# Local causal attention, head of each layer: norm bound inside the multiplication, one rotation operation, and q and k ahead of v

## Chip, cores and metric

One Trainium2 chip, eight NeuronCores. Each core runs the same program on its own share of the batch (4 of 32 sequences, in two steps of two), with all the weights, and no core waits for another. The metric is the device time in microseconds of the slowest core.

## What is computed

The reference is a chain of four residual blocks: cross attention on a context of 77 tokens, a two-layer local causal transformer, an attention with convolved scores, and a gated channel mix. The change is in the local transformer. Per layer, cut to what matters:

```python
h = shift_token(x)                       # upper half of the features comes from the token before
q, k, v = split(h @ wqkv, 3)             # 8 heads of 64
l2norm = lambda t: t / clip(norm(t, axis=-1), 1e-12)
q, k = l2norm(q) * qs, l2norm(k) * ks
q = q * cos * scale + rotate_half(q) * sin * scale     # rotate_half: (-second half, first half)
k = k * cos / scale + rotate_half(k) * sin / scale
o = softmax(8 * q @ k.T, causal, window 128) @ v       # queries of 128 see their own and the preceding block
x = x + o @ wo
x = x + ffn(layernorm(shift_token(x)))
```

Depth is 2, the width 256, a sequence 256 tokens. A step holds two sequences, that is four token tiles t = 0 to 3 of 128 tokens (tiles 0 and 1 are sequence bb = 0, tiles 2 and 3 bb = 1).

## The kernel before

The program is unrolled: two steps s, in each of them the cross attention, two local layers l, and the rest. Every engine has its own hand-written order of instructions, and semaphores tie them: `full_of(key)` says that PE has filled a bank, other signals (`sq_ready`, `qn_ready`, `qb_ready`, ...) count finished operations. PE takes PSUM banks from rings: ring 0 is banks 0 to 5 in turn, ring 1 banks 6 and 7; a `take` waits until the last reader of that bank is done. An engine works strictly in its order, so an instruction that waits holds up all behind it.

The head of a local layer runs from the first product of q to the local softmax; it runs four times (in the text, heads one to four: layers 0 and 1 of step 0, layers 0 and 1 of step 1). A row r is q (even) or k (odd) of one token tile, 128 tokens by 512, eight rows in a head.

- PE: `qkv_tokens` (L570, L573) makes q, k and v of a tile, six products of 512 columns each (float32 values as a high and a low part), in the order q, k, v of tile 0, then of tiles 1, 2, 3. `to_features` turns the second sequence's tokens ahead of tile 1. `turn_qk(t)` (L825) transposes the finished q and k of a tile; turns 0 and 1 follow tiles 2 and 3, turn 2 the first `local_scores` (L918), turn 3 the first turned probabilities (L938). `keep_clock` (L526) adds dummy multiplications in front of a wait.
- ACT: the square of a row (L1302), the copy of v into V2 (L1307), the root of the sums (L1313), copies of turned q and k (L1291, L1294), then the exponentials (L1237) and copies of turned probabilities. For each tile: both squares, then v, then both roots. A table load stands between roots and exponentials.
- DVE: for row r + 2 the sum of squares (L1851) and its lower bound 1e-24 (the clamp, L1853); for row r + 1 the reciprocal of the root (L1859), the multiplication of the row out of PSUM by it (L1864, to `qn`), the multiplication by the cosines (L1869, to `qa`). For the last two rows also the addition of `qa` and `qb` (L1877). Then the local softmax (L1841): the first unit after row 6, the second after the addition of row 6.
- POOL: the multiplication of the swapped halves of `qn` by the sines (L2202, to `qb`), as two operations of 256 elements; for rows 0 to 5 the addition of `qa` and `qb` (L2208).

`sq`, `qn` and `qb` hold two rows each, `qa` four.

## Time and profile before

| | |
|---|---|
| median of 3 runs | 836.76 us (831.45 to 840.87) |
| profiled execution | 834.46 us |
| span of its slowest core (core 0) | 832.7 us |
| spans of the eight cores | 800.9 to 832.7 us |
| mean granted TensorE clock, core 0 | 0.889 |
| busy, core 0 | PE 90%, DVE 66%, ACT 53%, POOL 51% |

The busy shares are means over the span; the stages differ. A timeline lists instructions of one engine in order of time: start and length in us, engine, line, operation, output and inputs, and in brackets the idle time in front of it and what ended that. A granted clock of 1.00 is 2.4 GHz, 0.50 is 1.2 GHz.

### The profile page before, as it was taken

Reading aid. Unit: us, or ns where it says so; the run is one execution under the profiler, and the core shown is the slowest. Engines: PE = TensorE matmul, PEld = TensorE weight load, DVE = VectorE, ACT = ScalarE, POOL = GpSimd, SP = SyncE. Lnnn points to the kernel's source line nnn. Section 1 sums busy time; section 2 is a strip of 40 time slices with the busy share of each in tenths; the row PEclk is TensorE's granted clock in tenths of the full one; section 3 lists DMA queues with packets and bytes.
Section 4 is the critical chain, followed back from the end, with each engine's and each line's share of the span. In section 5 each row is a group of like instructions: output and inputs, shape, how many; then the busy total and the mean of one; then the engine's idle time right before and its main releaser. Section 6 shows DMA issues by size and latency. Waiting matters only on the chain.

```text
span 832.7 us, 14962 instructions; the slowest of 8 cores (800.9 to 832.7 us)
## 1 busy us (share of the span) xinstructions
PE 749.3 (90%) x5232; PEld 638.0 (77%) x5258; DVE 545.5 (66%) x1683; ACT 441.9 (53%) x993; POOL 425.1 (51%) x493
## 2 busy tenths in 40 slices
PE   5889899978789968999998998999989988999986
PEld 4668698866579757888786777899879986878765
DVE  3878755639745754687668978554775655667655
ACT  1544774334664433666564645846377443666572
POOL 4856643417622626676523848426664226667520
PEclk8888888869889987999999997888888998999999
DMA  7910202031103038675300002000400205786300
GB/s 161 292 29 1 77 1 77 1 104 44 63 1 73 1 74 239 182 154 125 78 14 11 17 1 76 1 2 1 134 1 1 52 27 106 142 182 133 80 14 25
DMA packets 68258, 58.16 MB, mean 70 GB/s; under 512 B 6344, under 2 KB 65112, under 8 KB 68184
## 3 DMA queue, kind: packets, MB, share of 16 engines
q1 hardware_dynamic: 68184, 57.21, 27.9%
q8 instruction: 42, 0.69, 0.3%
q14 instruction: 32, 0.26, 0.1%
HBM read 49.59 MB, written 7.61 MB: 69 GB/s over the span
## 4 chain that ended last, share of the span: by engine, by line
PE 32%; DVE 12%; issue 5%; ACT 2%; DMA 1%; POOL 1%; SPq 1%; POOLq 0%; DVEq 0%; ACTq 0%
PE bank L1094 8%; PE bank L954 3%; PE bank L586 2%; PE bank L1107 2%; PE bank L555 2%; PE bank L938 1%; DVE h_cols L1864 1%; PE bank L882 1%; PE bank L918 1%; DVE o_cols L1869 1%; PE bank L1073 1%; DMA qk_cols<-tap_rows 1%; PE bank L589 1%; PE bank L858 1%; DVE ss L1851 1%
## 5 line engine op out<-in xcount | busy, mean ns | idle before, releaser
L1094 PE MATMUL bank<-qk_cols,o_cols 128*128 128x129 f32 x1024 | 131.0, 282 | 5.8 <-DVE mx L2052 3.6
L1094 PEld LDWEIGHTS bank<-qk_cols,o_cols 128*128 128x128 f32 x1024 | 122.4, 195 | 11.9 <-issue 5.7
L1237 ACT ACTIVATE e_cols<-e_cols,mx 128x256 f32<-128x256 f32 (+1 forms) x256 | 107.6, 479 | 16.6 <-DVE mx L1841 15.5
L1243 ACT COPY e_cols<-bank 128x512 f32<-128x512 f32 (+1 forms) x144 | 83.6, 581 | 59.5 <-PE bank L938 24.4
L2242 POOL TENSOR_TENSOR o_cols<-h_cols 128x256 f32<-128x256 f32 x128 | 76.0, 614 | 72.3 <-remote 41.0
L2202 POOL TENSOR_TENSOR h_cols<-h_cols,rotl 128x256 f32<-128x256 f32 x64 | 61.9, 986 | 37.9 <-DVE h_cols L1864 35.7
L2044 DVE TENSOR_TENSOR e_cols<-bank,third 128x512 f32<-128x512 f32 x64 | 44.1, 690 | 55.9 <-ACT third L1439 55.9
L2243 POOL TENSOR_TENSOR o_cols<-h_cols 128x512 f32<-128x512 f32 x64 | 73.4, 1146 | 0.0
L2222 POOL TENSOR_TENSOR h_parts<-h_cols,o_parts 128x256 fp32r<-128x256 f32 x48 | 35.6, 751 | 73.5 <-ACT o_parts L1362 73.3
L2143 POOL TENSOR_TENSOR rstd<-rstd,half 128x2 f32<-128x2 f32 x20 | 14.0, 701 | 107.0 <-DVE rstd L1673 107.0
L2156 POOL TENSOR_TENSOR low_w<-raw_w,high_w 128x1408 fp32r<-128x1408 f32 (+1 forms) x16 | 40.0, 2499 | 51.4 <-ACT high_w L1212 51.4
L954 PEld LDWEIGHTS bank<-V,e_cols 128*128 128x128 f32 x384 | 53.8, 218 | 5.5 <-issue 3.8
L954 PE MATMUL bank<-V,e_cols 128*128 128x65 f32 x384 | 56.7, 300 | 0.0
L1438 ACT COPY third<-bank 128x256 f32<-128x256 f32 x64 | 23.8, 372 | 52.9 <-PE bank L1094 52.2
L1356 ACT ACTIVATE h_cols<-bank,w_b 128x256 f32<-128x256 f32 (+1 forms) x48 | 22.7, 473 | 52.8 <-PE bank L589 52.2
L2007 DVE TENSOR_TENSOR h_cols<-bank,keepT 128x512 f32<-128x512 f32 x64 | 43.8, 689 | 10.6 <-PE bank L1034 7.8
L586 PE MATMUL bank<-F_high,low_w 128*128 128x256 f32 x176 | 49.7, 303 | 0.3 <-DVE xin L1539 0.3
L2052 DVE CUSTOM_DVE_ANT_0 e_cols<-e_cols,bank 128x256 f32<-128x256 f32 x128 | 48.5, 416 | 0.7 <-DVE e_cols L2044 0.7
L586 PE MATMUL bank<-F_high,high_w 128*128 128x256 f32 x176 | 48.0, 293 | 0.0
L1937 DVE SCALAR_TENSOR_TENSOR h_cols<-bank,w_b,h_cols 128x256 f32<-128x256 f32 (+1 forms) x48 | 22.5, 478 | 32.9 <-ACT h_cols L1356 32.8
L570 PE MATMUL bank<-high_qkv,F_high 128*128 128x512 f32 x96 | 42.1, 438 | 2.1 <-DVE hctx L1574 1.3
L1731 DVE RECIPROCAL rz<-bank 128x4 f32<-128x4 f32 (+1 forms) x40 | 7.7, 193 | 54.7 <-PE bank L954 47.8
(294 smaller groups left out, 2009.9 us busy)
## 6 DMA issues: line engine op xcount, KB each, us to landing
qk_cols<-tap_rows SPq DMA_DIRECT2D x64, 260.0 KB, 4.4
raw_qkv<-in_L_ffn_wqkv SPq DMA_DIRECT2D x4, 1536.0 KB, 8.5
raw_w<-in_w1p SPq DMA_DIRECT2D x4, 1408.0 KB, 11.8
key_parts<-qk_parts SPq DMA_DIRECT2D x16, 256.0 KB, 5.8
qk_parts<-query_parts SPq DMA_DIRECT2D x26, 128.0 KB, 3.3
qk_parts<-key_parts SPq DMA_DIRECT2D x26, 128.0 KB, 3.8
raw_w<-in_w2p SPq DMA_DIRECT2D x4, 768.0 KB, 13.0
raw_wo<-in_L_ffn_wo SPq DMA_DIRECT2D x4, 512.0 KB, 7.1
```

The lines of the kernel that those rows point to most:

```text
L570: mm(b[:, 0:INNER], F_high[:, k, t // 2, cols[k]], w["qkv"][:, k, col:col + INNER], start=k == 0 and w is HIGH, stop=False)
L586: mm(out, w["w1"][:, k, cols], F_high[:, k, bb, 1:T + 1], start=k == 0 and w is LOW, stop=False)
L954: last = mm(zs[h // 4][:, (h % 4) * (HD2 + 1):(h % 4 + 1) * (HD2 + 1)], PT[:, (u - 1) % PR, blk * P:(blk + 1) * P], V2[:, kt, h, :], start ...
L1094: last = mm(b[:, lo:lo + P + 1], S4[:, (u + 1) % DR, n, jt, :], band[:, (u + 1) % BR, n, jt:jt + P + 1][:, ::-1], start=j == 0 and jt == 0 ...
L1237: last = f(e, e, ACT.Exp, bias=mx[:, u % ER, g:g + 1], scale=sign)
L1243: copy(PT[0:rows, u % PR, :], bank_of(key)[0:rows, :]).then_inc(probs_turned, 1)
L2007: tt(S0[:, n % SR, :, 1:T + 1], b[:, :].rearrange("p (j i) -> p j i", j=2), keepT[:], ALU.mult).then_inc(s0_ready, 1)
L2044: tt(e, wide(bank_of(("c3m", n))[:, 0:T], [P, 2, T], 1), third[:], ALU.add).then_inc(pq_ready, 1)
L2052: last = v.tensor_tensor_reduce(e[:, i, :], e[:, i, :], bank_of(("c3o", n))[:, i * T:(i + 1) * T], 1.0, HUGE, ALU.add, ALU.min, mx[:, n % ...
L2202: last = g.tensor_tensor(b4[:, :, lo:lo + HD2 // 2], q4[:, :, hi:hi + HD2 // 2], wide(rotl[:, l, t % 2, 2 * i + 1, lo:lo + HD2 // 2], [P, ...
L2242: g.tensor_tensor(S4[:, u % DR, n], after, middle, op)
L2243: last = g.tensor_tensor(S4[:, u % DR, 0:4:3].rearrange("p e j q -> p j q e"), kept[:, :, 0:T].rearrange("p j (q e) -> p j q e", e=2), kep ...
```

## The change

The clamp of the sums of squares is taken out, and with it the signal `ss_ready`; the multiplication out of PSUM becomes a `scalar_tensor_tensor` that first takes the minimum of the reciprocal norm and 1e12. POOL's two half operations become one of 512 elements, which reads `qn` with its halves in reversed order. PE makes q and k of tiles 0 and 1 first; v comes one tile or more behind, turns 0 and 1 stand between q and k of tiles 2 and 3, and v of tile 3 comes after turn 2. All turns use ring 1. ACT follows the same order, each root on its own close behind the sum it needs. The wait of PE for the last v copy moves behind the second pair of local scores, and ACT's copy of turn 2 moves ahead of the first exponentials, that of turn 3 from the third unit to the second.

```diff
@@ -423,7 +423,7 @@
-ss_sum, ss_ready = signal("ss_sum", DEPTH * NT * 2), signal("ss_ready", DEPTH * NT * 2)
+ss_sum = signal("ss_sum", DEPTH * NT * 2)
...
@@ -815,8 +815,8 @@
     def turn_qk(t):
         for i, k in enumerate(("qT", "kT")):
             n = l * 2 * NT + 2 * t + i
-            b = take((k, l, t), (qkT_ready, n), ring=int(t < 2))
-            keep_clock(b, ((0, 0), (0, 0), (2, 2), (3, 1))[t][i])
+            b = take((k, l, t), (qkT_ready, n), ring=1)
+            keep_clock(b, ((0, 0), (0, 0), (0, 1), (2, 1))[t][i])
             if i == 0:
                 pe.wait_ge(qr_ready, due(qr_ready, it, l * NT + t))
             else:
@@ -825,19 +825,27 @@
                 last = tp(b[:, hp * P:(hp + 1) * P], qa[:, n % 4, hp * P:(hp + 1) * P], ident[:])
             last.then_inc(full_of((k, l, t)), 1)
-    for t in range(NT):
-        if t == 1:
-            to_features(2 + 2 * l, y, 1, ring=1)
-        if t == 2:
-            upper_in(2 + 2 * l, 1)
-        for i, k in enumerate(("q2", "k2", "v2")):
-            reader = (v2_ready, l * NT + t) if i == 2 else (qn_ready, l * 2 * NT + 2 * t + i)
-            qkv_tokens((k, l, t), reader, i * INNER)
-        if t >= 2:
-            turn_qk(t - 2)
-        if s == 0 and l == 1 and t == 0:
-            context_logits()
-    pe.wait_ge(v2_ready, due(v2_ready, it, l * NT + NT - 1))
+    def tokens_of(i, t):
+        reader = (v2_ready, l * NT + t) if i == 2 else (qn_ready, l * 2 * NT + 2 * t + i)
+        qkv_tokens((("q2", "k2", "v2")[i], l, t), reader, i * INNER)
+    tokens_of(0, 0)
+    tokens_of(1, 0)
+    to_features(2 + 2 * l, y, 1, ring=1)
+    tokens_of(0, 1)
+    tokens_of(1, 1)
+    if s == 0 and l == 1:
+        context_logits()
+    tokens_of(2, 0)
+    upper_in(2 + 2 * l, 1)
+    tokens_of(0, 2)
+    turn_qk(0)
+    tokens_of(1, 2)
+    tokens_of(2, 1)
+    tokens_of(0, 3)
+    turn_qk(1)
+    tokens_of(1, 3)
+    tokens_of(2, 2)
     n = 3 + 2 * l
...
@@ -913,7 +921,7 @@
-                b = take(key, (e2_ready, l * len(LOCAL) + n + par), after=("v2", l, NT - 2 + par) if n == 0 else None) if i == 0 else bank_of(key)
+                b = take(key, (e2_ready, l * len(LOCAL) + n + par)) if i == 0 else bank_of(key)
...
@@ -922,7 +930,9 @@
     local_scores(0)
     turn_qk(NT - 2)
+    tokens_of(2, 3)
     local_scores(2)
+    pe.wait_ge(v2_ready, due(v2_ready, it, l * NT + NT - 1))
     for u in range(len(LOCAL) + 1):
...
@@ -1293,28 +1303,53 @@
         b = bank_of(("kT", l, t))
         copy(KT2[:, :, t * P:(t + 1) * P], b[:, :].rearrange("p (h t) -> p h t", h=4)).then_inc(qkT_ready, 1)
-    for t in range(NT):
-        for i, k in enumerate(("q2", "k2")):
-            act.wait_ge(full_of((k, l, t)), full_at((k, l, t), it))
-            b = bank_of((k, l, t))
-            if t >= 1:
-                act.wait_ge(ss_sum, due(ss_sum, it, l * 2 * NT + 2 * (t - 1) + i))
-            f(sq[:, i, :], b[:, :], ACT.Square).then_inc(sq_ready, 1)
+    def squares(n):
+        t, i = divmod(n, 2)
+        key = (("q2", "k2")[i], l, t)
+        act.wait_ge(full_of(key), full_at(key, it))
+        if t >= 1:
+            act.wait_ge(ss_sum, due(ss_sum, it, l * 2 * NT + n - 2))
+        f(sq[:, i, :], bank_of(key)[:, :], ACT.Square).then_inc(sq_ready, 1)
+    def norms(n):
+        t, i = divmod(n, 2)
+        act.wait_ge(ss_sum, due(ss_sum, it, l * 2 * NT + n))
+        if t >= 1:
+            act.wait_ge(qn_ready, due(qn_ready, it, l * 2 * NT + n - 2))
+        f(rr[:, i, :], ss[:, i, :], ACT.Sqrt).then_inc(nrm_ready, 1)
+    def local_values(t):
         if s == 0 and l == 0 and t == 0:
             act.wait_ge(ones2_set, 1)
         act.wait_ge(full_of(("v2", l, t)), full_at(("v2", l, t), it))
         b = bank_of(("v2", l, t))
         copy(V2[:, t, :, 0:HD2], b[:, :].rearrange("p (h d) -> p h d", h=H2)).then_inc(v2_ready, 1)
-        for i in range(2):
-            n = l * 2 * NT + 2 * t + i
-            act.wait_ge(ss_ready, due(ss_ready, it, n))
-            if t >= 1:
-                act.wait_ge(qn_ready, due(qn_ready, it, n - 2))
-            f(rr[:, i, :], ss[:, i, :], ACT.Sqrt).then_inc(nrm_ready, 1)
-        if t == 0:
-            features_high(2 + 2 * l, 1)
-        if t >= 2:
-            turn_qk(t - 2)
+    squares(0)
+    squares(1)
+    norms(0)
+    features_high(2 + 2 * l, 1)
+    squares(2)
+    norms(1)
+    squares(3)
+    local_values(0)
+    norms(2)
+    squares(4)
+    norms(3)
+    turn_qk(0)
+    squares(5)
+    norms(4)
+    local_values(1)
+    squares(6)
+    norms(5)
+    turn_qk(1)
+    squares(7)
+    norms(6)
+    local_values(2)
+    norms(7)
     ahead(ACT.Exp)
...
@@ -1323,14 +1358,16 @@
+    turn_qk(NT - 2)
+    local_values(3)
     for u in range(len(LOCAL) + 1):
         if u < len(LOCAL):
             heads = len(local_groups(LOCAL[u][0])[0][1])
             exponentials(u, l * len(LOCAL) + u, heads, 512 // heads, e2_ready, p2_ready, sign=-1.0)
         if u >= 1:
             turned(u - 1, ("t2", l, u - 1), P, pt2_ready)
-        if u in (0, 2):
-            turn_qk(NT - 2 + u // 2)
+        if u == 1:
+            turn_qk(NT - 1)
...
@@ -1849,8 +1886,6 @@
             v.tensor_reduce(ss[:, i, :], sq[:, i, :].rearrange("p (h d) -> p h d", h=H2), AX_X, ALU.add).then_inc(ss_sum, 1)
-            dve.wait_ge(ss_sum, own(ss_sum, it))
-            ts(ss[:, i, :], ss[:, i, :], 1e-24, None, ALU.max).then_inc(ss_ready, 1)
...
@@ -1861,7 +1896,7 @@
-            tt(q4, b[:, :].rearrange("p (h d) -> p h d", h=H2), wide(rr[:, i, :], [P, H2, HD2], 2), ALU.mult).then_inc(qn_ready, 1)
+            stt(q4, wide(rr[:, i, :], [P, H2, HD2], 2), 1e12, b[:, :].rearrange("p (h d) -> p h d", h=H2), ALU.min, ALU.mult).then_inc(qn_ready, 1)
...
@@ -2196,12 +2231,10 @@
             pool.wait_ge(qr_ready, due(qr_ready, it, l * NT + t - 1))
             pool.wait_ge(kr_ready, due(kr_ready, it, l * NT + t - 1))
-        q4 = qn[:, i, :].rearrange("p (h d) -> p h d", h=H2)
-        b4 = qb[:, i, :].rearrange("p (h d) -> p h d", h=H2)
-        for lo, hi in ((0, HD2 // 2), (HD2 // 2, 0)):
-            last = g.tensor_tensor(b4[:, :, lo:lo + HD2 // 2], q4[:, :, hi:hi + HD2 // 2],
-                                   wide(rotl[:, l, t % 2, 2 * i + 1, lo:lo + HD2 // 2], [P, H2, HD2 // 2], 1), ALU.mult)
-        last.then_inc(qb_ready, 1)
+        q4 = qn[:, i, :].rearrange("p (h a d) -> p h a d", h=H2, a=2)[:, :, ::-1, :]
+        b4 = qb[:, i, :].rearrange("p (h a d) -> p h a d", h=H2, a=2)
+        sines = rotl[:, l, t % 2, 2 * i + 1, :].rearrange("p (a d) -> p a d", a=2)
+        g.tensor_tensor(b4, q4, wide(sines, [P, H2, 2, HD2 // 2], 1), ALU.mult).then_inc(qb_ready, 1)
         pool.wait_ge(qb_ready, due(qb_ready, it, l * 2 * NT + r))
             pool.wait_ge(qa_ready, due(qa_ready, it, l * 2 * NT + r))
```

## Rows read from the trace of the kernel before

**Rows 1.** Timeline of PE, first head: start, us, engine, line, op, count [idle before]

```profile
65.40 0.69 PE L573 MATMUL bank<-high_qkv,e_parts 128*128 128x512 f32 x2
...
66.97 0.70 PE L573 MATMUL bank<-high_qkv,e_parts 128*128 128x512 f32 x2
...
90.43 0.75 PE L825 MATMUL bank<-w_ident,o_cols 128*128 128x128 f32 x4 [1.27 <-POOL o_cols L2208]
...
95.39 1.09 PE L526 MATMUL bank<-w_ident 128*128 128x128 f32 x6 [1.44 <-DVE mx L1841]
```

**Rows 2.** Timeline of POOL in the first head; same columns

```profile
77.62 1.86 POOL L2202 TENSOR_TENSOR h_cols<-h_cols,rotl 128x256 f32<-128x256 f32 x2
79.56 1.28 POOL L2208 TENSOR_TENSOR o_cols<-o_cols,h_cols 128x512 f32<-128x512 f32 x1
80.80 1.88 POOL L2202 TENSOR_TENSOR h_cols<-h_cols,rotl 128x256 f32<-128x256 f32 x2
```

**Rows 3.** Timeline of DVE in the first head; same columns

```profile
69.44 0.17 DVE L1853 TENSOR_SCALAR ss<-ss 128x8 f32<-128x8 f32 x1
70.14 0.20 DVE L1859 RECIPROCAL rr<-rr 128x8 f32<-128x8 f32 x1 [0.52 <-ACT rr L1313]
...
71.10 0.69 DVE L1869 TENSOR_TENSOR o_cols<-h_cols,rotl 128x512 f32<-128x512 f32 x1
...
77.19 1.02 DVE L1869 TENSOR_TENSOR o_cols<-h_cols,rotl 128x512 f32<-128x512 f32 x1
78.13 0.67 DVE L1851 TENSOR_REDUCE ss<-h_cols 128x8 f32<-128x512 f32 x1
78.83 0.68 DVE L1853 TENSOR_SCALAR ss<-ss 128x8 f32<-128x8 f32 x1
79.43 0.19 DVE L1859 RECIPROCAL rr<-rr 128x8 f32<-128x8 f32 x1
79.65 0.69 DVE L1864 TENSOR_TENSOR h_cols<-bank,rr 128x512 f32<-128x512 f32 x1
...
93.26 1.22 DVE L1877 TENSOR_TENSOR o_cols<-o_cols,h_cols 128x512 f32<-128x512 f32 x1
```

**Rows 4.** POOL's multiplication line L2202 alone: min/median/max ns of one

```profile
L2202 POOL TENSOR_TENSOR h_cols<-h_cols,rotl x64: 714/1172/1247, 71.1 to 613.5; 128x256 f32<-128x256 f32 x64
```

**Rows 5.** POOL groups with shapes apart: line, op, count | busy us, mean ns

```profile
L2243 POOL TENSOR_TENSOR o_cols<-h_cols 128x512 f32<-128x512 f32 x64 | 73.4, 1146 | 0.0
```

**Rows 6.** Timeline of ACT in the first head; columns as in the timelines above

```profile
69.34 0.59 ACT L1307 COPY V<-bank 128x512 f32<-128x512 f32 x1 [1.03 <-PE bank L573]
```

**Rows 7.** Timeline of DVE: first reciprocal of heads two, three and four

```profile
188.94 0.20 DVE L1859 RECIPROCAL rr<-rr 128x8 f32<-128x8 f32 x1 [0.66 <-ACT rr L1313]
...
491.08 0.20 DVE L1859 RECIPROCAL rr<-rr 128x8 f32<-128x8 f32 x1
...
589.79 0.20 DVE L1859 RECIPROCAL rr<-rr 128x8 f32<-128x8 f32 x1 [0.85 <-ACT rr L1313]
```

**Rows 8.** Timeline of POOL in heads two, three and four

```profile
194.19 1.94 POOL L2202 TENSOR_TENSOR h_cols<-h_cols,rotl 128x256 f32<-128x256 f32 x2 [0.94 <-DVE h_cols L1864]
...
211.33 1.85 POOL L2202 TENSOR_TENSOR h_cols<-h_cols,rotl 128x256 f32<-128x256 f32 x2
...
511.25 1.85 POOL L2202 TENSOR_TENSOR h_cols<-h_cols,rotl 128x256 f32<-128x256 f32 x2
...
609.97 1.85 POOL L2202 TENSOR_TENSOR h_cols<-h_cols,rotl 128x256 f32<-128x256 f32 x2
```

**Rows 9.** Timeline of PE in heads two, three and four

```profile
222.71 0.60 PE L938 MATMUL bank<-w_ident,e_cols 128*128 128x128 f32 x4
...
523.23 0.70 PE L938 MATMUL bank<-w_ident,e_cols 128*128 128x128 f32 x4
...
620.27 0.70 PE L938 MATMUL bank<-w_ident,e_cols 128*128 128x128 f32 x4
```

**Rows 10.** Busy time by window, second head: us, PE, PEld, DVE, ACT, POOL, PEclk, DMA

```profile
216.00:218.00 2.00, 1.61 (x7) 1.62 (x8) 2.00 (x14) 1.64 (x5) 0.06 (x1) 0.50 0.00 0
```

## The prediction

> **What bounds the kernel now.** First the page. PE is the busiest engine, but a share over the whole span does not say what sets the pace of the changed stage, the head of a local layer: q, k and v of four token tiles, the norm and rotation of eight rows (q and k of each tile), and their turning into QT2 and KT2. It runs four times, two layers in each of two steps. The timelines of PE, POOL and DVE come next, in those stretches.
>
> PE makes a product of 512 columns in 1.57 us (65.40 to 66.97 [rows 1]), twelve in a head, and is done with them early. Then it waits: 1.27 us for POOL's addition (the k half of turn 2), and 1.44 us for a bank that DVE still reads [rows 1]. The engine it waits for is POOL. Its period for one row is 80.80 − 77.62 = 3.18 us [rows 2]: two halves, 1.86, a gap of 0.08, the addition, 1.24 to the next start. No idle time stands in these lines. DVE runs in lockstep, and part of its time is no work of its own: the clamp L1853 takes 0.17 us at 69.44 and 0.68 at 78.83, where it ends at 79.51, just behind POOL's second half (77.62 + 1.86 = 79.48); the multiplication L1869 (77.19, 1.02 long) ends 0.6 us behind POOL's addition, which the next POOL start puts at 77.62 [rows 2, 3]. DVE waits for POOL twice a row, and POOL waits for DVE too: one half costs 0.71 us at best and 1.17 at the median [rows 4], so L1869 keeps POOL out for 1.86 − 2 × 0.714 = 0.43 us a row. So POOL with this block sets the pace, and the local softmax, which follows row 6 on DVE, starts with POOL's row 6 (211.33, 511.25, 609.97 in heads two, three and four [rows 8]).
>
> From there to the third turn of probabilities on PE it is 620.27 − 609.97 = 10.30 us in head four, but 222.71 − 211.33 = 11.38 in head two and 523.23 − 511.25 = 11.98 in head three [rows 8, 9]. In head two PE then ran at a granted 0.50, its 1.2 GHz level [rows 10], after its waits; I take head three for the same.
>
> **The change part by part.** *The rotation in one operation.* I take 1.28 us for 512 elements, what the addition of that size takes (79.56 [rows 2]); a four-dimensional read of 512 on POOL takes 1.15 [rows 5], the two halves without their waits 1.43 [rows 4]. No row shows a reversed middle dimension. With the 0.43 us for which L1869 keeps POOL out, the operation takes 1.71 instead of 1.86, and the period is 1.71 + 0.08 + 1.24 = 3.03. That is 0.15 a row; six rows stand ahead of row 6's start: 0.9 us a head, 3.6 in four. Bounds: with 1.15 us it is 0.28 a row, 6.7 in all; with 1.43 nothing; and if L1869 no longer met a POOL operation, the period is 1.28 + 0.08 + 1.24 = 2.60, which is 0.58 a row, 13.9 in all. I take 3.6, as POOL stays the slower engine: DVE needs 0.70 (78.13 to 78.83) for the reduction, 0.22 (79.43 to 79.65) for the reciprocal and 0.69 for the first multiplication [rows 3] before it asks for L1869 again. With 0.69 for that itself it is 2.3 us of work in a period of 3.03, so DVE waits and POOL does not.
>
> The row shows POOL kept out for 0.43 us of an L1869 that takes 0.69 alone (71.10 [rows 3]). The Trainium skill (SBUF — State Buffer, section "Who interferes with whom") says that a DVE instruction with two SBUF inputs contends with a GpSimd instruction that reads SBUF, and that whichever issues first keeps the shared ports for its whole instruction. Counted so, from the end of POOL's addition, POOL would lose all of L1869, the period would be about 3.3 us, and the rows would win nothing; that is a rival below.
>
> *The clamp.* DVE's step from L1853 to the reciprocal is 0.60 us [rows 3]. In the steady part it is a wait for POOL, so taking it away only gives DVE slack. It counts in two places. At the head's start it is 0.17 us on the way to the first reciprocal. In head two the clamp of row 2 held DVE until POOL's addition was over, and POOL then stood 0.94 us idle for row 1 [rows 8]: that idle time goes. The minimum moved into the first multiplication: a two-operation form over PSUM and SBUF instead of a one-operation form, 512 elements either way; no row has it, I take no change. If it cost 0.1 us more it would lie in DVE's slack but for two rows a head, under 1 us in all.
>
> *q and k ahead of v, on ACT too.* The first root now waited behind the copy of v of tile 0 (69.34, begun after 1.03 us of waiting [rows 6]); DVE's first reciprocal shows 0.52 us idle for it at 70.14 [rows 3], 0.66 at 188.94 and 0.85 at 589.79, none at 491.08 [rows 7]. With the clamps (0.17, and 0.09 more where the second was ahead of it too) the gain is 0.78, 0.83, 0.20 and 1.02: 2.8 us. What else is moved: PE turns the second sequence's features before q of tile 1, so in the first head it waits some 0.6 us for y; POOL needs rows 2 and 3 later than that, so nothing. Turn 0 stands ahead of k of tile 2, turn 1 ahead of k of tile 3: PE waits there for POOL's additions of rows 1 and 3, about 1 to 2 us each. From such an addition it is a turn (0.75), a product (1.57 [rows 1]), ACT's square, DVE's reduction and the steps to the first multiplication (under 1 us each), some 5 us, to the k row that POOL takes up three rows, about 9 us, later: covered. If that cover went, each turn would cost its excess.
>
> v of tile 3 now comes after turn 2, and ACT copies it ahead of the first exponentials: POOL's row 5 addition, some 1.6 us earlier than the 90.4 at which PE got it [rows 1], then turn, product and copy (0.75 + 1.57 + 0.59 [rows 1, 6]) end at about 91.7, and the first exponentials cannot begin sooner. They do not end the chain: the second ones do, and these follow softmax 1, which on DVE stands behind L1877 (to 94.48 [rows 3]). All turns use banks 6 and 7: the 1.44 us wait at 95.39 goes [rows 1]; the outputs of tile 0 then wait for ACT's copies of turn 3, moved one unit earlier for it. L1877 now waits for the whole last rotation and not for its first half: 1.28 − 0.71 = 0.57 us later against row 6's start. In head one PE's last long wait ends at 95.39 [rows 1], 0.9 us behind L1877, and from there PE's own products lead to the third turn; with that wait gone I leave the tail at 10.3. The bound is 0.57 lost a head, 2.3 in all. Four dummy multiplications fewer a head: PE is waiting there, nothing. SP's wait for v of tile 3 before it loads the next layer's qkv weights ends some 5 us later; their first reader is in the FFN, behind the whole attention: nothing, and 5 us a layer if that cover were gone.
>
> *The slow level.* The excess of two tails, 1.07 and 1.68, is 2.75 us. In the new tail v of tile 3 (1.6 us) fills the longest wait; I count it all as gained.
>
> Sum: 3.6 + 0.94 + 2.8 + 2.75 = 10.1 us. The profiled execution took 834.5 us (span 832.7), so 824.4; it lies 2.3 under the median of the runs shown, so on that footing 826.7.
>
> **The rivals.**
>
> (a) *L1869 no longer meets POOL.* 13.9 instead of 3.6 for the rows: 10.3 more, 816.4. For it: DVE gets slack. Against: POOL is never idle in rows 2, so a DVE operation that wants its port always finds it at work.
>
> (b) *POOL is kept out for the whole L1869.* The operation is then 1.28 + 0.69 = 1.97, the period 3.29, 0.11 worse: −2.6 instead of +3.6, 832.9. Against: the 0.43 above.
>
> (c) *PE falls to its slow level in the new waits.* PE now stands still 1 to 2 us at turns 0, 1 and 2; in head one waits of 1.27 and 1.44 us [rows 1] were followed by no slow tail, in heads two and three there was one. If every head has one such spell at the 1.68 us above, and none is recovered: 10.1 − 2.75 − 6.7 = 0.6, 836. For: two of four tails have it now. Against: products fill what lies between.
>
> (d) *Slower: the reversed read is dear on POOL.* If the operation takes 2.56 us (1.28 doubled), the period is 2.56 + 0.43 + 1.32 = 4.31, 1.13 a row worse: 27.1 lost against 6.5 won, 857.4. It decides from where the row loses 6.5 / 24 = 0.27 us: an operation of 1.7 us without waits. Against: rows 5, a four-dimensional read at 1.15.
>
> **How the numbers follow.** Forecast 0.52, own range 820 to 832; (a) 0.10, (b) 0.10, (c) 0.20, (d) 0.08. About 1% (8.4 us) is what a measurement of this kernel can tell from no change. Faster by more: 0.40 of the forecast and (a), 0.50. Slower by more: (d), 0.08. The rest 0.42: 0.12 of the forecast, (b) and (c). The range runs from (a), 816.4, to (c), 836: 816 to 836, which leaves out (d) and the outer edges of (a) and (c), under 0.2.
>
> **What would show it.** POOL: one rotation of 1.6 to 1.8 us a row in place of two, period near 3.03 (2.6 is (a), 3.3 (b), over 3.5 (d)). DVE: no L1853, L1869 longer, about 1.4 us, as it now does all the waiting. First reciprocals 0.2 to 1.0 us earlier; row 6 on POOL 1.7 to 2.7 earlier than now, counted from the head's first product; tails near 10.3 in all heads, granted clock never 0.50 there. I am wrong if POOL shows idle time between rows (then PE or ACT feeds too late), or if heads get shorter and the stages behind them longer.

## The result, and the profile after

The changed kernel took 812.79 us (median of 4 runs, 809.91 to 819.2) where the kernel before took 836.68 (831.45 to 840.87): ratio 0.970, interval 0.960 to 0.980. The forecast was 826.7, with a range of 816 to 836. Medians are of all runs; ratios, and whatever is called undisturbed below, leave out runs in which one die ran at a lower clock than the other.

Spans and clocks of some cores, first before, then after:

```profile
core 0: 832.7 us, clock 0.889
...
core 3: 800.9 us, clock 0.968
...
core 6: 825.3 us, clock 0.916
```

```profile
core 0: 792.2 us, clock 0.976
...
core 6: 808.1 us, clock 0.933
```

The slowest core was core 0, it is now core 6: 24.6 us less. The page's busy line for the new one:

```profile
PE 727.0 (90%) x5226; PEld 610.2 (76%) x5226; DVE 541.0 (67%) x1651; ACT 441.7 (55%) x993; POOL 419.3 (52%) x461
```

**The head.** POOL on core 6, first head, and one row of head two:

```profile
75.49 1.74 POOL L2237 TENSOR_TENSOR h_cols<-h_cols,rotl 128x512 f32<-128x512 f32 x1
77.31 1.28 POOL L2241 TENSOR_TENSOR o_cols<-o_cols,h_cols 128x512 f32<-128x512 f32 x1
78.55 1.74 POOL L2237 TENSOR_TENSOR h_cols<-h_cols,rotl 128x512 f32<-128x512 f32 x1
...
194.22 1.79 POOL L2237 TENSOR_TENSOR h_cols<-h_cols,rotl 128x512 f32<-128x512 f32 x1 [0.35 <-DVE h_cols L1899]
```

One rotation of 1.74 us a row stands where two halves took 1.86 [rows 2], and the period is 78.55 − 75.49 = 3.06 (3.18 before). All 32 rotations agree (min, median, max in ns):

```profile
L2237 POOL TENSOR_TENSOR h_cols<-h_cols,rotl x32: 1713/1740/1803, 69.3 to 589.4; 128x512 f32<-128x512 f32 x32
```

DVE in the same stretch, and its first reciprocals of heads two and four:

```profile
77.55 1.59 DVE L1904 TENSOR_TENSOR o_cols<-h_cols,rotl 128x512 f32<-128x512 f32 x1
79.06 0.67 DVE L1888 TENSOR_REDUCE ss<-h_cols 128x8 f32<-128x512 f32 x1
79.66 0.19 DVE L1894 RECIPROCAL rr<-rr 128x8 f32<-128x8 f32 x1
79.88 0.69 DVE L1899 SCALAR_TENSOR_TENSOR h_cols<-rr,bank 128x512 f32<-128x512 f32 x1
...
183.48 0.19 DVE L1894 RECIPROCAL rr<-rr 128x8 f32<-128x8 f32 x1
...
567.70 0.19 DVE L1894 RECIPROCAL rr<-rr 128x8 f32<-128x8 f32 x1
```

The clamp is gone, the folded minimum costs nothing (0.69, as L1864 in [rows 3]), and all of DVE's waiting is now in L1904 (old L1869): 1.59 us for an operation of 0.69. No reciprocal waits any more (0.66 and 0.85 in [rows 7]). PE's tail in the first head:

```profile
92.06 0.72 PE L948 MATMUL bank<-w_ident,e_cols 128*128 128x128 f32 x4 [0.67 <-ACT e_cols L1247]
92.60 0.71 PE L526 MATMUL bank<-w_ident 128*128 128x128 f32 x4
93.14 0.70 PE L825 MATMUL bank<-w_ident,o_cols 128*128 128x128 f32 x4
```

The 1.44 us of waiting for a bank in front of L526 [rows 1] are gone; in the heads that ran at 1.00, PE waits 0.37 to 0.39 us there, in front of L825, for DVE's addition.

**The sum, stretch by stretch.** I cut each head as the prediction did: *start* is from PE's first product to POOL's first rotation, *rows* from there to POOL's row 6, *tail* from row 6 to the third turn of probabilities. Differences of starts in the timelines, slowest core before (core 0) and after (core 6), us:

| head | start | rows | tail |
|---|---|---|---|
| one | 7.02 → 6.00 | 19.19 → 18.36 | 10.31 → 10.18 |
| two | 6.70 → 5.87 | 21.38 → 18.92 | 11.38 → 10.17 |
| three | 6.39 → 5.96 | 19.17 → 18.36 | 11.98 → 10.17 |
| four | 6.74 → 5.21 | 19.17 → 18.33 | 10.30 → 10.17 |
| gain | 3.8 (forecast 2.8) | 4.9 (3.6 + 0.94) | 3.3 (2.75) |

That is 12.0 where the sum had 10.1: each term within about 1 us. Measured to the first product of the outputs (L954, now L964), heads are 13.7 us shorter. The attention behind them, from there to its last output product, is another 8.4 shorter, on which the prediction had nothing: 27.0 → 27.2, 36.5 → 32.9, 27.0 → 24.6 and 27.0 → 24.6. The rest of the span gives 2.5. So the account is 13.7 + 8.4 + 2.5 = 24.6. Part of it is the clock: core 0 ran heads three and four at a granted clock of 0.81, core 6 at 1.00. By the medians of cores without that, heads are 10.3 us shorter (table of the experiments).

**Two things outside the sum.** First, the clock. Window rows (us, busy of PE, PEld, DVE, ACT, POOL, granted clock, DMA share, GB/s) around the start of the fourth head, before on core 0, after on core 6:

```profile
560.00:600.00 40.00, 40.00 (x249) 37.47 (x249) 22.46 (x53) 21.07 (x49) 25.34 (x26) 0.81 0.23 70
```

```profile
560.00:600.00 40.00, 34.29 (x222) 27.86 (x220) 31.11 (x80) 24.11 (x55) 25.71 (x18) 1.00 0.20 70
```

Before, core 0 ran at 0.81, between the two levels, from 23 to 186 us and again from 491 to 652, with short falls to 0.50 in between; core 1 likewise, cores 6 and 7 once, cores 2 to 5 never. After, cores 2 to 7 have one such stretch, in the first step, and cores 0 and 1 none. The attention alone shows the price: 27.0 to 27.2 us at 0.81, 23.9 before and 24.6 after at 1.00. The page "TensorE: Matmul & The Clock Gate" of the Trainium skill (section "Seeing it yourself") tells of a peak-current limiter that takes a whole die to 13/16 of the clock, 0.8125. These traces show that level, but in pairs of cores.

Second, the attention of head two. DVE, POOL and PE before, core 0:

```profile
225.54 3.22 DVE L1587 TENSOR_TENSOR hctx<-hctx,am 1x308 f32<-1x308 f32 x1
...
225.28 3.15 POOL L2156 TENSOR_TENSOR low_w<-raw_w,high_w 128x1408 fp32r<-128x1408 f32 x1 [3.73 <-ACT high_w L1212]
...
229.51 1.16 PE L526 MATMUL bank<-w_ident 128*128 128x128 f32 x8 [2.79 <-DVE mx L1841]
```

DVE's multiplication of one partition (the context weights) starts 0.26 us behind POOL's weight operation and ends 0.33 us behind it, 3.22 us for work of 0.47; PE waits 2.79 us for what DVE does next and falls to 0.50. On core 3 it started first and took 0.47. After, on core 6, DVE is 0.07 us ahead:

```profile
216.45 0.47 DVE L1624 TENSOR_TENSOR hctx<-hctx,am 1x308 f32<-1x308 f32 x1
...
216.52 3.43 POOL L2191 TENSOR_TENSOR low_w<-raw_w,high_w 128x1408 fp32r<-128x1408 f32 x1 [1.40 <-ACT high_w L1222]
```

Before, six of eight cores were held so (attention 36 to 44 us, the other two 30.6 and 32.2); after, none (31.3 to 32.9).

### The profile page after: what moved, and what is told of

The parts are those of the page before. It is cut to its first block, busy times and chain, and to the rows that moved or that the text cites. A ratio compares the mean times of both kernels' runs of the same rounds, so it can differ in the third digit from the quotient of the medians.

```text
span 808.1 us, 14861 instructions; the slowest of 8 cores (792.2 to 808.1 us)
## 1 busy us (share of the span) xinstructions
PE 727.0 (90%) x5226; PEld 610.2 (76%) x5226; DVE 541.0 (67%) x1651; ACT 441.7 (55%) x993; POOL 419.3 (52%) x461
## 4 chain that ended last, share of the span: by engine, by line
PE 28%; DVE 12%; issue 6%; ACT 5%; POOL 2%; POOLq 0%; DVEq 0%; ACTq 0%
PE bank L1104 9%; PE bank L1117 2%; PE bank L555 2%; ACT e_cols L1247 2%; PE bank L964 1%; PE bank L1083 1%; DVE h_cols L1899 1%; PE bank L586 1%; PE bank L1044 1%; DVE ss L1888 1%; PE bank L1108 1%; PE bank L866 1%; DVE xn L1717 1%; DVE mx L1776 1%; PE bank L712 1%
## 5 line engine op out<-in xcount | busy, mean ns | idle before, releaser
L1104 PEld LDWEIGHTS bank<-qk_cols,o_cols 128*128 128x128 f32 x1024 | 122.6, 195 | 10.5 <-issue 5.7
L1247 ACT ACTIVATE e_cols<-e_cols,mx 128x256 f32<-128x256 f32 (+1 forms) x256 | 107.6, 479 | 11.8 <-DVE mx L1878 10.3
L2275 POOL TENSOR_TENSOR o_cols<-h_cols 128x256 f32<-128x256 f32 x128 | 75.9, 614 | 71.9 <-PE bank L1108 65.7
L2237 POOL TENSOR_TENSOR h_cols<-h_cols,rotl 128x512 f32<-128x512 f32 x32 | 55.8, 1743 | 30.5 <-DVE h_cols L1899 30.5
L964 PEld LDWEIGHTS bank<-V,e_cols 128*128 128x128 f32 x384 | 48.6, 199 | 4.7 <-issue 3.2
L964 PE MATMUL bank<-V,e_cols 128*128 128x65 f32 x384 | 51.8, 282 | 0.0
L1972 DVE SCALAR_TENSOR_TENSOR h_cols<-bank,w_b,h_cols 128x256 f32<-128x256 f32 (+1 forms) x48 | 22.5, 477 | 31.4 <-ACT h_cols L1393 31.3
L1117 PE MATMUL bank<-w_ident,e_cols 128*128 128x128 f32 x256 | 39.3, 276 | 1.4 <-ACT e_cols L1253 1.4
## 6 DMA issues: line engine op xcount, KB each, us to landing
raw_w<-in_w2p SPq DMA_DIRECT2D x4, 768.0 KB, 12.7
```

The source lines that it names most:

```text
L964: last = mm(zs[h // 4][:, (h % 4) * (HD2 + 1):(h % 4 + 1) * (HD2 + 1)], PT[:, (u - 1) % PR, blk * P:(blk + 1) * P], V2[:, kt, h, :], start ...
L1104: last = mm(b[:, lo:lo + P + 1], S4[:, (u + 1) % DR, n, jt, :], band[:, (u + 1) % BR, n, jt:jt + P + 1][:, ::-1], start=j == 0 and jt == 0 ...
L1117: last = tp(b[:, (jt * 2 + i2) * P:(jt * 2 + i2 + 1) * P], E[:, (u - 1) % ER, i2 * T + jt * P:i2 * T + (jt + 1) * P], ident[:])
L1247: last = f(e, e, ACT.Exp, bias=mx[:, u % ER, g:g + 1], scale=sign)
L2237: g.tensor_tensor(b4, q4, wide(sines, [P, H2, 2, HD2 // 2], 1), ALU.mult).then_inc(qb_ready, 1)
L2275: g.tensor_tensor(S4[:, u % DR, n], after, middle, op)
```

## The experiments

They ran on six more chips (B to G; A is that of the result). What a chip does to the kernel before is part of the answer, so its undisturbed median is given each time. The second measure is free of the 0.81 stretches: the time from a head's first product to the last output product of its attention, median over the profiled cores that had under 16 us at 0.81 in it ("none": no such core). "Heads" is the sum of the four heads alone, to the first product of the outputs, and "held" the number of the eight cores on which DVE's one-partition multiplication took over 3 us in head two.

| kernel | head one | two | three | four | sum | heads | held |
|---|---|---|---|---|---|---|---|
| before | 58.7 | 75.1 | 58.0 | 59.3 | 251.1 | 141.8 | 6 |
| before again (e13) | 59.3 | 75.0 | 58.0 | 57.9 | 250.2 | 140.7 | 5 |
| e5 before, POOL behind | 59.9 | 68.4 | 58.6 | 59.7 | 246.6 | 142.8 | 0 |
| e1 one rotation | 60.4 | 76.6 | 61.3 | 61.1 | 259.4 | 149.5 | 7 |
| e2 bound | 59.8 | 79.6 | 59.2 | 59.9 | 258.5 | 143.3 | 8 |
| e7 both edits | 59.6 | 69.0 | 59.8 | 60.3 | 248.7 | 143.3 | 4 |
| e10 banks | 58.3 | 67.2 | 58.2 | 58.0 | 241.7 | 136.7 | 0 |
| e16 order | none | 68.1 | 60.1 | 59.4 | |  | 0 |
| e3 order, banks | 58.2 | 66.2 | 58.2 | 57.3 | 239.9 | 134.0 | 0 |
| e11 order, edits | 58.3 | 65.8 | 58.0 | 57.2 | 239.3 | 135.8 | 0 |
| e15 edits, banks | 58.0 | 65.7 | 58.0 | 57.7 | 239.4 | 134.3 | 0 |
| after | 57.5 | 64.7 | 57.5 | 56.8 | 236.5 | 131.5 | 0 |
| e19 after, POOL behind | 57.5 | 64.3 | 57.5 | 56.8 | 236.1 | 131.1 | 0 |

"Banks" is one piece of the new order: turns 2 and 3 in banks 6 and 7. Three more traces of the changed kernel (e6, e14, e18) give sums of 236.5 to 237.7 and heads of 131.1 to 131.5, so differences of a microsecond say nothing. Of the 14.6 us between before and after, 5.2 are the attention of head two (36.5 → 31.3), which is long where a core is held. With POOL behind in both kernels (e5, e19) the difference is 10.5.

### One part alone (chip B, before 813.7 us)

e1, the rotation only:

```diff
-for lo, hi in ((0, HD2 // 2), (HD2 // 2, 0)):
-    last = g.tensor_tensor(b4[:, :, lo:lo + HD2 // 2], q4[:, :, hi:hi + HD2 // 2], ...)
+g.tensor_tensor(b4, q4, wide(sines, [P, H2, 2, HD2 // 2], 1), ALU.mult).then_inc(qb_ready, 1)
```

> The kernel before with one part of the change: the two half rotations on POOL become one operation with swapped halves. By the forecast's first term: rotation 1.86 to 1.71 us, period of a row 3.18 to 3.03, six rows a head, so heads 0.9 us shorter each, 3.6 us in all, ratio about 0.996; the attention behind head two unchanged at 36 to 44 us on six cores. Rival (this part alone carries the gain, as POOL sets the pace of everything behind it): ratio 0.97 to 0.98, and heads shorter by 2 us or more.

827.7 us, ratio 1.017 (1.014 to 1.020): slower, against both theories. POOL and DVE in head three, core 2:

```profile
487.08 1.29 POOL L2206 TENSOR_TENSOR o_cols<-o_cols,h_cols 128x512 f32<-128x512 f32 x1
489.32 1.80 POOL L2202 TENSOR_TENSOR h_cols<-h_cols,rotl 128x512 f32<-128x512 f32 x1 [0.94 <-DVE h_cols L1864]
...
487.21 1.20 DVE L1853 TENSOR_SCALAR ss<-ss 128x8 f32<-128x8 f32 x1
...
507.53 1.76 DVE L1877 TENSOR_TENSOR o_cols<-o_cols,h_cols 128x512 f32<-128x512 f32 x1
...
510.20 1.65 PE L526 MATMUL bank<-w_ident 128*128 128x128 f32 x6 [0.88 <-DVE mx L1841]
```

The period does fall to 3.02 to 3.08, but the earlier addition now catches the clamp (1.20 us for 0.17), and POOL stands the 0.94 us of [rows 8] in this head too: rows 19.40, not 19.2. Then L1877 waits for the whole rotation, 1.76 where it took 1.22 [rows 3], and PE waits 0.88 us for the bank where the kernel before waited 0.34 on this core. Tails of this core are 11.7 to 12.7 us. The windows of this tail on core 2, in the kernel before and in e1 (the granted clock stands third from the end):

```profile
503.00:513.00 10.00, 8.27 (x53) 6.35 (x54) 7.34 (x35) 8.61 (x20) 6.30 (x6) 0.83 0.00 1
```

```profile
504.00:514.00 10.00, 7.58 (x34) 6.21 (x35) 8.04 (x35) 7.75 (x18) 5.03 (x4) 0.59 0.00 1
```

0.83 against 0.59 in the same stretch of the tail: in this head PE is at 0.50 for 10.2 us, in the kernel before for 3.4. The longer wait (from 509.32 to 510.20) is not what brings it there, as the clock falls ahead of it, behind waits for POOL and DVE:

```profile
504.70 0.66 PE L825 MATMUL bank<-w_ident,o_cols 128*128 128x128 f32 x4 [1.91 <-POOL o_cols L2206]
506.20 2.08 PE L918 MATMUL bank<-qk_cols 64*128 64x256 f32 x8 [0.84 <-DVE mx L1841]
```

```profile
506.00:508.00 2.00, 1.80 (x8) 1.27 (x8) 1.93 (x6) 1.97 (x7) 1.30 (x2) 0.50 0.00 0
```

On cores 1 and 4 the third head has the same waits (1.92, 0.84, 0.88 to 0.89), 3.4 us at 0.50 and a tail of 10.0. What makes a fall last stays open.

e2, the bound only:

```diff
-ts(ss[:, i, :], ss[:, i, :], 1e-24, None, ALU.max).then_inc(ss_ready, 1)
-tt(q4, b[:, :].rearrange(...), wide(rr[:, i, :], [P, H2, HD2], 2), ALU.mult).then_inc(qn_ready, 1)
+stt(q4, wide(rr[:, i, :], [P, H2, HD2], 2), 1e12, b[:, :].rearrange(...), ALU.min, ALU.mult).then_inc(qn_ready, 1)
```

> The kernel before with one part of the change: the bound on the norm folded into the multiplication, no operation of its own and no wait for it. By the forecast: 0.17 us at each head's start, 0.94 us of POOL's idle time in head two, the period of a row on POOL unchanged at 3.18 (DVE only gains slack): 1 to 2 us in all, ratio about 0.998. Rival (DVE is the pace after all): period below 3.1, heads 1 us or more shorter each, ratio 0.995 or less. Attention behind head two unchanged at 36 to 44 us on six cores, unless the shift of head two alone moves DVE's one-partition multiplication ahead of POOL's weight operation; then about 31 and ratio about 0.99.

823.0 us, ratio 1.012 (1.008 to 1.016). Rows of head two gain 1.6 us (21.36 → 19.78, core 2 each), the others nothing: slack, as forecast. But all eight cores are held in head two, whose attention is 41 to 44 us on the six cores without 0.81, and most tails there are 10.4 to 11.7. So most of the loss is the stall (median 43.5 where the kernel before has 36.5); the heads are 1.5 us longer, little outside the 140.7 to 142.8 of the kernel before and e5.

e3, the changed kernel with both edits undone, so the order and the banks:

> The changed kernel with the two other parts undone: POOL's rotation in two halves, and the bound as an operation of its own, so only the order (q and k ahead of v, turns between) is new. By the forecast: starts 2.5 us and the tails at the slow clock 2.75, about 5 us, ratio about 0.994. Theory now (PE no longer falls to its lower clock level in the tails, and less of the time behind head two): nearly no stretch at 0.50 in heads, at most two cores with one; 10 us or more, ratio 0.98 to 0.985. Rival (the stretches at 0.50 went because POOL is quicker): as many of them as before, ratio 0.994.

One undisturbed run, 804.5 us (before 813.7). Heads 33.6, 34.1, 33.6, 32.7 on every core, tails 9.64, head two's attention 31.3 to 32.9, and the median time at 0.50 in heads two and three is zero. Order and banks together do most of it; the edits add 2 to 3 us (239.9 → 236.5 to 237.7). Why no tail falls to 0.50 any more is argued, not shown: ahead of turn 2 PE waited 2.05 us for POOL's addition in the kernel before, and in 17 of the 22 heads whose tails ran free of 0.81 it fell to 0.50 in the tail; in e3 that wait is 0.8 to 1.0 us, in the changed kernel 0.7, and no tail falls in 64 heads. But five of the 22 had the same wait and no fall.

### Edits without the order (chip C, before 829.3)

e7 has the edits of e1 and e2 and the old order.

> The kernel before with the two edits in place (rotation in one operation, bound folded in) and the old order. Each of them alone was slower by 1.2 to 1.7%, with more stretches at 0.50 in the tails. By the forecast's terms: 3.6 for the rows, 0.94 and some 0.7 at the starts, 5 us, ratio 0.994. Theory now (without v of tile 3 in the tail PE falls to its lower level behind DVE's longer addition): tails 7 to 10 us at 0.50 in three or four heads of most cores, heads 36 us and longer, ratio 1.005 to 1.02. Rival (the two parts help only together): heads below 34, ratio below 0.995.

827.1 undisturbed, ratio 0.997 (0.993 to 1.001). Together they do shorten the rows (18.4 us, as in the changed kernel), so each needs the other; the tails (9.99, 9.99, 12.05 and 12.75 on core 0) give it back at 0.50.

### Which piece of the order

e10, the kernel before with the banks alone (chip D, before 815.1):

```diff
-b = take((k, l, t), (qkT_ready, n), ring=int(t < 2))
+b = take((k, l, t), (qkT_ready, n), ring=1)
...
-if u in (0, 2): turn_qk(NT - 2 + u // 2)      # ACT
+if u in (0, 1): turn_qk(NT - 2 + u)
```

> The kernel before with one piece of the new order alone: the turns of tiles 2 and 3 go to banks 6 and 7 as the others do (and ACT copies turn 3 one unit earlier, as the changed kernel does), so that PE no longer waits there for a bank that DVE's softmax still reads (1.44 us in head one, 0.3 to 0.9 in the traces of the parts). Theory (that wait, which stands last before PE falls to its lower level, makes the tails slow): stretches at 0.50 in the tails go, heads 33 to 34.5 us in place of 34 to 38, ratio 0.985 to 0.995. Rival (the early turns 0 and 1 and the early starts make the head): heads within 0.7 us of those of before, ratio 0.997 to 1.003.

807.9 us, ratio 0.990 (0.988 to 0.993). This one piece gives 9.4 of the 14.6 us. But 7.9 of that are in head two, where no core was held; by the heads alone it is 5.1 of 10.3. Its rows are as long as before (19.2), its tails 9.63 to 10.22; PE now waits 3.2 us ahead of turn 2 for ACT's copies of turn 1 (core 2, head one):

```profile
87.72 1.22 PE L526 MATMUL bank<-w_ident 128*128 128x128 f32 x4 [3.23 <-ACT qk_cols L1291]
```

Each of its 32 heads still has a fall to 0.50, most of 3.4 us, and most of these have a tail of 9.64.

e11, the changed kernel with the first of these lines undone:

> The changed kernel with this one piece undone: turns 2 and 3 in the ring of six banks again. Theory: PE waits there for DVE's softmax again, 0.3 to 1.5 us, and falls to 0.50 in tails; heads 34 to 36 in place of 32 to 33, median core 4 to 8 us slower than the changed kernel on cores without a stretch at 0.81; the 0.7 us by which the attention of the changed kernel is longer (24.6 against 23.9) goes. Rival: heads within 0.5 us of the changed kernel, and the attention 0.7 us shorter, so 2 to 3 us faster than it.

804.8 us, 0.987 (0.984 to 0.990). Between the two: heads 0.9 to 1.3 us longer, attention 0.5 shorter, 2.8 us lost in all. e15 (edits and banks, old order) and e16 (order alone, old banks), on chip E, before 826.0 in its three undisturbed runs:

> The kernel before with both edits in place and the new banks of turns 2 and 3, but the old order of q, k and v. Theory (a wait for a bank behind the longer addition on DVE was what made the edits useless alone): heads 33 to 34 us, less than those of the banks alone (33.6, 35.9, 33.6, 33.5), head two near 34.5, ratio 0.985 to 0.99. Rival (the order is needed): heads 35 us or more, ratio above 0.993.

> The changed kernel with both edits undone and turns 2 and 3 in the ring of six banks again, so that only the order of q, k, v and the early turns is new. Theory (order and banks each fill the same wait; either is enough): heads 34 to 35 us, 1 us above the order with the new banks (33.6, 34.1, 33.6, 32.7), ratio 0.988 to 0.993. Rival (order without the banks gives nothing): heads 35 to 38 with stretches at 0.50 in the tails, ratio 0.997 or above.

818.1 and 819.7 us, both 0.993 (0.987 to 0.998). By the table each pair of the three pieces (order, banks, edits) reaches 239.3 to 239.9, all three 236.5. By the heads alone, where the stall plays no part, only the banks pay by themselves (141.8 → 136.7). The edits alone gain nothing (143.3), nor does the order alone (107.1 in heads two to four, 107.0 before); yet order and edits together reach 135.8. So the gains of the pieces don't add, in either direction.

e8 puts v of tile 3 ahead of the first scores again, and ACT's copy of it (not shown) ahead of the load of the exponential:

```diff
+tokens_of(2, 3)
 local_scores(0)
 turn_qk(NT - 2)
-tokens_of(2, 3)
```

> The changed kernel with one move undone: the product for v of tile 3 stands ahead of the first scores and its copy on ACT ahead of the load of the exponential, instead of behind turn 2. Theory (that product is what keeps PE at its upper level in the tail): stretches of 3 to 10 us at 0.50 come back in the tails of heads, heads 1 to 3 us longer than the 32 to 33 of the changed kernel, median core 3 to 8 us slower than the changed kernel of the same batch. Rival (the rest of the order does it): no stretch at 0.50 in the tails, heads within 0.5 us.

My theory fell: heads 33.0, sum 236.3, ratio 0.973 (0.966 to 0.981) against the changed kernel's 0.976 beside it. That product is not what keeps PE at its upper level. The dummies do so in part, e12 (chip D):

```diff
-keep_clock(b, ((0, 0), (0, 0), (0, 1), (2, 1))[t][i])
+keep_clock(b, 0)
```

> The changed kernel without the four dummy multiplications a head that it keeps (one at turn 2, three at turn 3). If they keep PE at its upper level in the tail: stretches at 0.50 come back, heads 1 to 3 us longer. If PE waits there anyway, as the forecast had it for the four that were taken out: heads within 0.3 us, ratio to the changed kernel 1.

807.1 us, 0.989 (0.986 to 0.991). In 9 of the 32 heads a fall of 3.4 us to 0.50 is back in the tail, and these are 1.4 us longer, with an attention 0.6 to 0.7 shorter in all but one. The sum is 237.3, no more than in other traces of the changed kernel. On core 3, whose second head is among the nine, head two's stall is back too (3.22 us, attention 37.8).

### The stall in head two

e5, the kernel before with POOL held behind DVE's multiplication:

```diff
 for i, piece in enumerate(FFN_PIECES):
+    if s == 0 and l == 1 and i == 1:
+        pool.wait_ge(aw_ready, due(aw_ready, 0, 0))
```

> The kernel before with one wait added: in the second layer of the first step POOL starts its second weight operation (3.15 us) only behind DVE's one-partition multiplication of the context weights, so that the two cannot run at once. Theory (that multiplication waits for POOL's whole operation, PE waits for it, and falls to its lower clock level): DVE's operation 0.47 us on all eight cores in place of 3.2 on six, the attention of head two 30 to 33 us in place of 36 to 44, 4 to 8 us on the slowest core, ratio 0.990 to 0.995, the heads untouched. Rival (PE's wait there has another cause): attention of head two stays at 36 to 44, ratio 1.

DVE and POOL, core 1:

```profile
214.87 0.47 DVE L1587 TENSOR_TENSOR hctx<-hctx,am 1x308 f32<-1x308 f32 x1
...
215.41 3.18 POOL L2156 TENSOR_TENSOR low_w<-raw_w,high_w 128x1408 fp32r<-128x1408 f32 x1 [2.62 <-DVE hctx L1587]
```

0.47 on all eight cores and an attention of 30.6 to 32.1: the cause of the stall is shown. The time did not move (813.5 undisturbed, 0.998, 0.992 to 1.004); there the price I expected on the slowest core was wrong, though the median core went from 807.7 to 805.7 us. In all traces the cores that are held are those on which POOL's operation began ahead of DVE's (by 0.07 to 0.34 us); where DVE was ahead, by 0.07 us at the least, none is.

> The kernel before, for a second trace of it. Theory: a core without a stretch at 0.81 spans 798 to 819 us, the attention of head two is 30 to 32 us on some cores and 35 to 44 on others, and DVE's one-partition multiplication takes about 3.2 us on exactly the long ones. Rival (that operation is long for another reason): long operations and long attentions don't go together.

814.3 us, 1.000 (0.997 to 1.004). Five of eight cores held (3.22 us; attention 36.5 to 43.2), three free (0.47; 32.0 to 32.2): they go together on every core.

### How much of it is the chip

> The changed kernel unaltered, timed once more beside the kernel before. In the traces of the first comparison a core without a stretch at a granted 0.81 took 801 to 810 us before and 792 to 802 after; with one such stretch 818 to 825 and 802 to 808; the slowest cores before had two. Theory: the change itself is worth 8 to 11 us on cores without a stretch (about the 10.1 us of the forecast), and the rest of the first result's 24 us is the number of those stretches on the slowest core, which differs from chip to chip; here the median core of before was 808, so 797 to 800 for this kernel, and a ratio of 0.985 to 0.99. Rival (the change keeps the chip from a second stretch, whatever the chip): ratio 0.97 again and no core with two stretches in this kernel.

Chip C: 811.3 us, before 829.3; 0.976 (0.971 to 0.982).

> The changed kernel unaltered, once more beside the kernel before, for a chip on which the kernel before shows few long stretches at 0.81 (before 811 to 819 us in the last runs). Theory: without such stretches the ratio is 0.985 to 0.99, as heads and head two's attention give 8 to 11 us; if this chip does show them, before goes to 827 to 835 and this kernel stays at 806 to 814. Rival: 0.97 to 0.976 here too, with the kernel before below 820.

Chip E: 825.0 us (815.8 in the two undisturbed runs), 0.989 (0.977 to 1.001): unclear. But its trace has the stall again on two cores; core 1, DVE and POOL, whose attention took 39.1 us:

```profile
218.06 3.41 DVE L1624 TENSOR_TENSOR hctx<-hctx,am 1x308 f32<-1x308 f32 x1
...
217.99 3.15 POOL L2191 TENSOR_TENSOR low_w<-raw_w,high_w 128x1408 fp32r<-128x1408 f32 x1 [1.40 <-ACT high_w L1222]
```

POOL was 0.07 us ahead here, 0.07 behind in the result's trace.

> The changed kernel unaltered beside e17 and the kernel before on one chip. Last stage 186.5 to 188.5 us as in its three earlier traces; ratio to the kernel before 0.985 to 0.99 if this chip shows few long stretches at 0.81, 0.97 to 0.976 if it shows two on the slowest cores of the kernel before.

Chip F: 806.9 undisturbed, before 815.6; 0.991 (0.987 to 0.995). e19 is the changed kernel with the wait of e5:

> The changed kernel with the wait of e5 added: POOL's second weight operation starts only behind DVE's one-partition multiplication. Theory: that multiplication 0.47 us on all eight cores, attention of head two 31 to 33 us on all, everything else as in the changed kernel (heads 32.2 to 33.0); on a chip with few long stretches at 0.81 a ratio of 0.985 to 0.991 to the kernel before. Rival: POOL's later start makes the FFN weights late and the attention of head two longer than 33 us.

Chip G: 804.9 us, before 814.5; 0.988 (0.985 to 0.992), 0.47 us on all eight cores, attention 31.3 to 32.9. The stall is shut out at no cost; that this is faster than the changed kernel was not measured side by side.

So the changed kernel takes 807 to 816 undisturbed on four chips, the kernel before 814 to 837 on seven. On chips C and E, in undisturbed runs, some core was under a mean clock of 0.905 (in the traces: two stretches at 0.81) in 17 of 27 runs of kernels with the old order (before 4 of 12, e7 7 of 7, e15 6 of 8), in none of 25 with the new one. That the order keeps the second stretch away rests on these two chips and the result's trace, and why it should isn't settled.

### Two tries at a better kernel

e9 moves the additions of rows 1, 3 and 5 to DVE (chip C):

```diff
-LATE = (2*NT-2,2*NT-1)
+LATE = (1,3,5,2*NT-2,2*NT-1)
```

> The changed kernel with the additions of rows 1, 3 and 5 moved from POOL (1.24 us each) to DVE (0.69 us each), as rows 6 and 7 have it. If POOL sets the pace of the head: up to 0.55 us a moved row, 1 to 1.6 us a head, 4 to 6 us in all, ratio about 0.993 against the changed kernel. Rival (DVE, with 2.3 us of work in a period of 3.05, becomes the pace, or the head's end is set by PE): heads as long or longer, 0 to 4 us slower.

822.4, 0.990 (0.984 to 0.996) against 0.976 of the changed kernel beside it: slower. Head one, core 2:

```profile
81.36 1.75 POOL L2237 TENSOR_TENSOR h_cols<-h_cols,rotl 128x512 f32<-128x512 f32 x1 [1.57 <-issue]
...
81.88 1.78 DVE L1912 TENSOR_TENSOR o_cols<-o_cols,h_cols 128x512 f32<-128x512 f32 x1
```

The addition on DVE stands behind POOL's rotation, 1.78 us in place of 0.69, and POOL stood 1.57 us idle ahead of that rotation.

The last stage, from the last local attention to the end, is longer after the change: 186.5 to 188.3 us against 180.8 to 186.5. e17 fills waits at the start of the convolution attention there (chip F):

```diff
+keep_clock(b, 3 if first == 0 else 0)     # in pair_parts
...
 scores(0)
+values(1)
 scores(2)
 pair_parts(4)
-values(1)
```

> The changed kernel with a filler at the start of the convolution attention: v of tile 1 moved ahead of the second pair of scores, where PE waits 1.4 us for DVE, and three dummy multiplications ahead of the first pair, where it waits 0.9 to 1.4. Theory (PE falls to its lower level in these waits, and that is what gives 3 to 4 us of the gain back in the last stage): at most 7 us at 0.50 there in place of 10 to 17, last stage 183 to 185 us in place of 186.5 to 188.5, 2 to 4 us faster than the changed kernel beside it. Rival (the waits are set by DVE and the longer spell costs nothing): last stage 186 or more, within 1 us of the changed kernel.

807.2 undisturbed, 0.989 (0.983 to 0.994), beside 806.9 of the changed kernel: nothing, last stage 184.8 to 188.8. By the traces the longer stage comes with order and banks together (e3 185.9 to 189.9; e10 182.8 to 185.0, e16 183.1 to 184.0; order and edits, e11, lie on both sides, 182.2 to 187.6). The code of that stage is the same in both kernels, and its length goes with the time that PE spends at 0.50 in it: 180.8 us with 1.8 (before, core 2), 183.4 with 7.2 (before, core 3), 187.9 with 18.3 (after, core 6), 188.3 with 21.4 (after, core 1). The difference begins some 40 us into the stage, before on core 3 and after on core 6:

```profile
660.00:680.00 20.00, 17.98 (x107) 15.58 (x108) 9.96 (x26) 7.93 (x21) 13.59 (x18) 0.83 0.44 92
```

```profile
660.00:680.00 20.00, 15.84 (x74) 11.89 (x74) 8.60 (x25) 4.45 (x12) 11.88 (x16) 0.66 0.39 115
```

The first fall there lasts 0 to 6.8 us before and 10.2 to 17.1 after. e17 had 8.6 to 11.6 us at 0.50 in the stage on four cores (184.8 to 186.4) and 14.8 to 19.2 on the other four, so its theory held on half of them and not on the slowest. What makes the falls longer is open.

## Why the prediction was wrong

*The step that failed* is the last of the sum: "The profiled execution took 834.5 us (span 832.7), so 824.4". It took core 0's time as given outside the terms and changed nothing there but the four heads up to the third turn. That core's span held two stretches at 0.81 and a stalled operation. Of the 24.6 us, 4.9 are the attentions of heads three and four (27.0 → 24.6 each) at another clock and 3.7 that of head two, whose stall was gone; 2.5 lie elsewhere, and the heads gave 13.7 where the sum had 10.1, some of it from the clock again. On chip F the changed kernel gained 8.7 us, and e19 on chip G 9.6, near the 10.1 of the sum, but by luck: 14.6 us in the four stages of head and attention stand against some 4 given back in the last stage, and the sum had no term for the attentions or the last stage.

*Rows*: forecast 3.6 + 0.94, measured 4.9; period forecast 3.03, measured 3.06. The term held by two errors that cancel. I took 1.28 us for the rotation and 0.43 for what L1869 keeps POOL out. In the rows after, POOL starts at 78.55, DVE's L1904 ends at 77.55 + 1.59 = 79.14, POOL ends at 80.29: kept out for 0.59, own work 1.15, which is the 4-dimensional read of [rows 5]. All 32 rotations end 1.12 to 1.16 us behind the end of the L1904 they meet. So POOL is kept out until DVE's operation ends, as the Trainium skill says (SBUF — State Buffer, section "Who interferes with whom"), and rival (b) was wrong by its price, not by its rule. Nor do the rows come from the rotation: alone (e1) it gained nothing, as the clamp then stalled. The prediction had costed the clamp in the steady rows at nothing.

*Starts*: 2.8 forecast, 3.8 measured. *Tails*: 10.3 forecast, 10.17 to 10.18 in all four heads, with luck in it. The 10.30 that the prediction took as free of the slow level was a tail at 0.81; at 1.00 and without a fall the old tail takes 9.46 (core 4, heads one and three). The prediction was right about where, wrong about what: v of tile 3 was to fill the wait (e8: it need not), while the bank, to which it gave one clause, is the only piece that pays by itself (e10).

*L1877 0.57 us later* was real (1.76 in e1), and the sum had left it at nothing. With order and banks it costs 0.54 a head (tails 9.64 in e3, 10.18 with the edits), close to the bound of 2.3 in all. Without them it went with far more: the tails of e1 are 49.4 us in all on core 2, before 42.1, with 34 us of its heads at 0.50 against 20. Longer spells at the slow level are rival (c)'s mechanism, seen with the rotation alone; that L1877 brings them isn't shown.

*"L1869 about 1.4"*: 1.59. *"Granted clock never 0.50 there"*: held in the tails of the result's trace. *"Stages behind them longer"*: named as a sign of error, and seen.

## What to carry to other kernels

Before summing against the slowest core, compare the cores: what differs between cores that do the same work, stretch by stretch, belongs to the run, and a change may shift it either way. Where edits aim at one critical ring, price them as a set: here each edit alone was slower by over 1% (the bound for the most part by the stall), and any two of the three pieces shortened the heads by 6.0 to 7.8 us of the 10.3 of all three. Look also for an event that a change only shifts: 5.2 of the 14.6 us are a stall that left or came back with the timing. Two engines that meet within a tenth of a microsecond are worth an explicit wait, since any edit ahead of them decides the order anew.

## What the hardware showed

A DVE multiplication of one partition and 308 elements can take 3.2 to 3.4 us for 0.47 when a POOL operation is already under way, and a clamp of 128x8 took 1.20 for 0.17 behind POOL's addition; DVE's reduction (0.67) and the multiplication out of PSUM (0.69) kept their length beside POOL. A POOL rotation ended 1.12 to 1.16 us behind the DVE operation it met, in 32 of 32 rows, and the 1.74 us that the profile gives it include that wait. The same waits of PE (1.92 and 0.84 us in the third heads of e1) were followed by 3.4 us at 0.50 on two cores and 10.2 on others, and the same last stage took 180.8 us with 1.8 of them at 0.50 and 188.3 with 21.4. The long stretches at 0.81 lasted mostly 140 to 160 us, came in pairs of cores, and made an attention of 23.9 us take 27.0; chip D showed only short ones, of 2 to 15 us.
